# Transformer block with mixture of experts: order of exponentials, tile results and prefix sums in steps 6 to 8

**Profile.** One profiled execution on the slowest core, in us unless ns is written; L12 is line 12 of the kernel. 1 busy time (PEld: TensorE's weight loads), 2 busy tenths in 40 slices (PEclk: granted clock), 3 DMA queues, 4 the chain that ended last, 5 costly groups with the idle time before them and its releaser, 6 DMA issues.

```text
span 338.3 us, 5284 instructions
## 1 busy us (share of the span) xinstructions
PE 287.0 (85%) x1792; PEld 227.2 (67%) x1792; DVE 221.7 (66%) x713; ACT 144.8 (43%) x277; POOL 124.1 (37%) x145
## 2 busy tenths in 40 slices
PE   7999879875999899989899989999629799999900
PEld 5564554553768677767887679889626689999800
DVE  4389999978489869499853744565880735456206
ACT  3374442479443648044453564654000555333200
POOL 3201661490202030413003174454768326456730
PEclk9999999999899999999999999999957799999975
DMA  7996021000300000000000001001111412311148
GB/s 250 404 384 256 0 62 65 0 2 0 125 0 2 0 3 1 0 3 0 2 0 0 3 24 42 0 27 43 40 40 49 128 47 74 101 33 45 51 132 271
DMA packets 12202, 22.90 MB, mean 68 GB/s; under 512 B 1936, under 2 KB 6416, under 8 KB 11536
## 3 DMA queue, kind: packets, MB, share of 16 engines
q1 hardware_dynamic: 8976, 16.98, 14.4%
q0 software_dynamic: 2048, 4.25, 3.8%
q10 hardware_dynamic: 1152, 1.33, 1.1%
HBM read 13.02 MB, written 9.54 MB: 67 GB/s over the span
## 4 chain that ended last, share of the span: by engine, by line
PE 55%; DVE 14%; issue 8%; ACT 8%; POOL 7%; DMA 6%; ACTq 1%; POOLq 0%; DVEq 0%
PE ps L1304 51%; POOL line L422 3%; DMA wide<-chosen 2%; DMA wmod_sb<-in_wmod 2%; DVE qp L912 1%; PE ps L1642 1%; ACT xm L496 1%; POOL rstd L391 1%; DVE nd L929 1%; DVE phi L886 1%; ACT hid L626 1%; POOL phi L419 1%; PE ps L1326 1%; DMA phi<-line 1%; DVE kv L904 1%
## 5 line engine op out<-in xcount | busy, mean ns | idle before, releaser
L1304 PE MATMUL ps<-w_sb,hid 128*128 128x128 f32 x448 | 52.8, 276 | 0.6 <-DVE acc L1008 0.6
L1304 PEld LDWEIGHTS ps<-w_sb,hid 128*128 128x128 f32 x448 | 51.7, 192 | 1.8 <-DVE acc L1008 0.9
L626 ACT ACTIVATE hid<-ps,s_sb 128x512 f32<-128x512 f32 x56 | 37.5, 684 | 19.4 <-PE ps L1304 18.9
L1304 PE MATMUL ps<-h2h,w1h 128*128 128x512 f32 x80 | 36.5, 456 | 4.6 <-ACT hid L626 4.3
L422 POOL DMA_INDIRECT line<-h3r,dest_i x32 | 31.3, 979 | 16.0 <-issue 8.5
L1304 PE MATMUL ps<-h2l,w1h 128*128 128x512 f32 x80 | 32.1, 401 | 0.0
L1304 PE MATMUL ps<-h2h,w1l 128*128 128x512 f32 x80 | 32.0, 400 | 0.0
L1304 PE MATMUL ps<-kv,c_sb 128*128 128x512 f32 x64 | 30.4, 597 | 1.3 <-DVE qp L912 1.3
L1304 PEld LDWEIGHTS ps<-wd_sb,hid 128*128 128x128 f32 x256 | 29.7, 192 | 0.8 <-ACT hid L297 0.2
L912 DVE TENSOR_TENSOR qp<-ps,phi 128x1024 f32<-128x1024 f32 x16 | 19.5, 1218 | 16.1 <-PE ps L1304 16.1
L1304 PE MATMUL ps<-wd_sb,hid 128*128 128x128 f32 x256 | 30.0, 275 | 0.0
(11 more groups left out here) (219 smaller groups left out, 573.9 us busy)
## 6 DMA issues: line engine op xcount, KB each, us to landing
line<-wuh SPq DMA_DIRECT2D x8, 262.0 KB, 13.4
phi<-line SPq DMA_DIRECT2D x8, 262.0 KB, 2.7
wd_sb<-in_w_down SPq DMA_DIRECT2D x1, 2048.0 KB, 12.7
chosen<-wuh SPq DMA_DIRECT2D x4, 512.0 KB, 11.0
wst<-in_w_up SPq DMA_DIRECT2D x2, 1024.0 KB, 5.0
x_sb<-in_x SPq DMA_DIRECT2D x4, 256.0 KB, 7.8
wst<-in_w SPq DMA_DIRECT2D x1, 1024.0 KB, 8.7
w_sb<-in_w SPq DMA_DIRECT2D x1, 1024.0 KB, 9.4
```

The costliest lines, as they stand in the source:

```text
L626: a_.activation(hidden(e, u % FC), ps[:, B_UP[u % 2], :], ACT.Silu, bias=s_sb[:, c:c + 1]).then_inc(hid_ready, 1)
L1304: return m.matmul(o, l, r, start=start, stop=stop)
```

**Old kernel.**

- time, median of 3 runs: 340.12 us (339.88 to 344.66)
- profiled execution: time: 340.13 us
- profiled execution: span: 338.3 us
- PE, TensorE products, busy: 287.0 us (85%)
- DVE, VectorE, busy: 221.7 us (66%)
- ACT, ScalarE, busy: 144.8 us (43%)
- POOL, GpSimd, busy: 124.1 us (37%)
- share of PE in the chain that ended last: 55%

**Reference program.**

```python
x = x + conv_pointwise(x)                        # three taps, then 128 x 128
q, k, v = split(x @ w_qkv.T)                     # 16 heads of 8
q_phi, k_phi = elu(rope(q)) + 1, elu(rope(k)) + 1
kv_prefix = cumsum(k_phi[..., :, None] * v[..., None, :], axis=1)
k_prefix = cumsum(k_phi, axis=1)
attn = einsum(q_phi, kv_prefix) / (sum(q_phi * k_prefix) + 1e-6)
x = x + sigmoid(delta @ w_gate.T + b_gate) * (attn @ w_o.T)
h = layernorm(x) * ln_g + ln_b
gw = softmax(h @ w_moe_gate.T)                   # 4 experts, all of them used
ffn = sum over e of gw[e] * (silu(h @ w1[e].T + b1[e]) @ w2[e].T + b2[e])
out1 = x0 + ga * (x + ffn)
# then: layer norm, top-2 routing to 8 experts with capacity 512, gelu experts, combine
```

**Patch.** In step 6, ScalarE copies tile 5's transposed result before it evicts block 0's `h2T`, and TensorE transposes that result before block 0's transposes. The high part of an up weight that ScalarE made at the end of step 6 is made in step 7. In step 7, ScalarE's order becomes: query, high part, exponentials of block 2, exponentials of block 0's mixture weights, two silus, normalisation of block 3, result of tile 6, two silus; it was: query, normalisation, two silus, both exponentials, two silus, result. TensorE leaves out six warming products in step 7, and transposes tile 6's result between the two pairs of up products, not behind them. In step 8, TensorE computes tile 8's prefix sums before expert 0's down products, not behind them.

```diff
--- before.py
+++ after.py
@@ -708,14 +708,23 @@
                     query(s)
                     if b == 1:
                         xhat2(0)
+                        attended(s)
                     if live(b - 1):
                         h2T_evac(b - 1)
                     silus(2)
+                    if b != 1:
+                        attended(s)
+                if f == 3 and b == 1:
+                    query(s)
+                    high_part(s - 1)
+                    phi_exp(b + 1)
+                    mix_exps(b - 1)
+                    silus(0)
+                    xhat(LAST)
                     attended(s)
-                if f == 3:
+                    silus(2)
+                if f == 3 and b != 1:
                     query(s)
-                    if b + 2 == LAST:
-                        xhat(LAST)
                     silus(0)
                     if live(b - 3):
                         route_exps(b - 3)
@@ -727,7 +736,7 @@
                     attended(s)
                     if b + 2 < LAST:
                         xhat(b + 2)
-                if s < 2 * E1:
+                if s < 2 * E1 and s != BT + 2:
                     high_part(s)
             route_exps(LAST - 1)
             for e in range(E1):
@@ -1559,8 +1568,10 @@
                     attention("q")
                     if live(b - 2):
                         mix_weights_transpose(b - 2)
+                    if b == 2:
+                        attention("p")
                     downs()
-                    attention("pa")
+                    attention("a" if b == 2 else "pa")
                     if b == 0:
                         transposes(B_D, xh, xh_ready, 2, hT_ps, hT_ready)
                         warm(10, B_DN)
@@ -1601,24 +1612,25 @@
                     attention("qp")
                     if b == 1:
                         warm(14, B_DN)
+                        attention("a")
                     if live(b - 1):
                         transposes(B_D, xm, xm_ready, b, h2T_ps, h2T_ready)
                     ups(2)
                     if live(b - 3):
                         route_logits(b - 3)
                     downs()
-                    attention("a")
+                    if b != 1:
+                        attention("a")
                 if f == 3:
                     attention("qp" if b == 1 else "q")
-                    if b == 1:
-                        warm(6, B_DN)
                     if live(b - 1):
                         mix_logits(b - 1)
                     ups(0)
-                    attention("" if b == 1 else "p")
+                    attention("a" if b == 1 else "p")
                     downs()
                     ups(2)
-                    attention("a")
+                    if b != 1:
+                        attention("a")
                     if b == 0:
                         warm(10, B_DN)
             E0 = LAST * E1
```

**Effect.** The edit saved 1.5% of the run time.

The changed kernel took 335.88 us (median; 334.98 to 336.19) and the kernel before, run beside it, 340.37 us (339.88 to 344.66). The ratio is 0.9854, with a 95% interval of 0.9821 to 0.9888; it is worked out from the single runs and so is not quite the quotient of the medians, which differ by 4.49 us. The forecast was 335.4 us, in a range of 333.3 to 338.0.

A forecast was written before the change was run, and what follows sets the result against it. TensorE was taken to set the pace in steps 6 to 8, standing still for ScalarE. About 7.3 us removed, less 2.8 us of new waits, gave 4.5 us net; predicted 335.4 us, range 333.3 to 338.0.

The forecast's parts named there:

- The table loads: ScalarE, step 7: with block 2's exponentials ahead of the first silus, two of three function table loads go, 2.56 us.
- The clock: TensorE after the 3.95 us wait, granted clock 0.75 over 84 to 90 us: about 0.9 us of slow up products go.
- The feared opposite: Without warming products the clock stays low, 5 us are lost, end about 341 us; over 2% slower: chance 0.03.
- Tile 5's early result: TensorE's 1.68 us wait at tile 7's query transpose goes; 0.4 us come back as prefix 7 waits for VectorE.
- The six warming products: TensorE, step 7: leaving them out removes 0.82 us.
- The new waits: TensorE: silu about 1.3 us, block 3's transposes and expert 1 about 1.1 us, VectorE's tail 0.4 us; 2.8 us together.
- The early sums of tile 8: Step 8, sums ahead of the down products: costs TensorE nothing and ends VectorE's wait of 4.13 us.
- Lasting to the end: VectorE's later work shifts at least as far as TensorE's, so the 4.5 us were expected to last to the end.

**Why the prediction was right, and where it was off.**

The main cause: ScalarE's order in step 7. Before, it changed function tables three times there (silu, exponential, silu, 1.28 us each), and TensorE stood still for 3.95 us until the silus after the third load had freed a bank. With block 2's exponentials ahead of all four silus there is one load and that wait is 0.17 us. With the old step 7 alone put back in the changed kernel (ScalarE's order, and with it the place of one weight's high part and of TensorE's transpose of tile 6's result), the time was 339.43 us. The stretch between ScalarE's copies of tile 4's and of tile 7's result was 30.15 us, against 30.10 before and 25.80 with the whole change. Between the two pairs of silus ScalarE spent 4.73 us before, with two loads and the exponentials, and 1.58 us after, with the normalisation and the copy of a result; no run gave the two loads, the exponentials and the normalisation a share each.

The table loads. The forecast said two of three would go, 2.56 us of ScalarE. They went. The Trainium skill, "ScalarE: Activation LUTs", section "Table sets: the hidden batching unit", tells the reader to batch activations by table set; this trace agrees, with one load left of three once all four silus stood together behind the exponentials.

The clock. The forecast gave it 0.9 us. Warming products put into the idle wait of the kernel before left the wait as long as it was, raised the granted clock from 0.75 to 1.00 over 84 to 90 us, and shortened the stretch by 0.88 us. The forecast's number is near that in part by luck. The 0.75 is an average: 0.50, the lower level (1.2 GHz), from 84.05 to 86.95 us, and nearly the full clock behind. Expert 1's six up products took 2.69 us there and 1.47 us at the full clock, 1.22 us less; in that run a new wait of 0.19 us for ScalarE took a part of it. The feared opposite, a low clock because the six warming products are gone, did not come: it was 1.00 over 78 to 90 us.

Tile 5's early result. The forecast was 1.68 us less 0.4 us, so 1.28 us. With that result late again in the changed kernel the stretch was 26.85 us, 1.05 us longer. The term was a little too large: the wait for VectorE's tail of tile 6, which takes its place, was 0.62 us.

The six warming products. The forecast took their busy time, 0.82 us. Products overlap in the record, and from their first start to the next product's start there were only 0.66 us. Two kernels with the new step 7 and the late result, one with these products and one without (and with tile 8's early sums, which are worth nothing), differ by the same 0.66 us in the stretch.

The new waits. The forecast had 2.8 us; the trace has 0.62 us for VectorE's tail, 1.21 us for the silu, 0.39 + 0.17 us ahead of and behind block 3's transposes (forecast 1.1 us), and 0.66 us that were not forecast, ahead of the transpose of block 0's mixture weights: 3.05 us. Half of the forecast 1.1 us came, and the wait that was not forecast made up for the other half by luck. Removed are 1.68 + 3.95 + 0.17 (a silu wait that is gone in its old place) + 0.66 + 0.88 = 7.34 us. The balance is 4.29 us, and the stretch shows 4.30. That they agree to 0.01 us is chance: the clock's 0.88 us is from the kernel with the filled wait, and the balance counts waits alone, not the overlap of products that is lost at each of them. The forecast of 4.5 us was near because the short and the long terms nearly cancelled. Its own sum gives 340.12 - 4.5 = 335.6 us, not the 335.4 us stated; the 0.2 us change nothing in the range.

The early sums of tile 8. The forecast counted the end of VectorE's 4.13 us wait as what keeps VectorE's later work in step. The wait ended, and TensorE lost nothing by it, but the gain did not need it, and here the forecast's reasoning failed: with the sums behind the down products again, VectorE waited 3.14 us, and the kernel took the same 335.88 us. TensorE asks for tile 8's result only a step later: in the changed kernel VectorE had it at 88.58 us, and ScalarE copied it at 106.37 us. So the wait was slack, and the shift reached the end without the early sums.

Lasting to the end. The gain lasted: every copy of a result from tile 8 to tile 15 came 4.55 to 4.61 us earlier, the stretch's 4.30 and 0.29 of the start.

The parts do not add in every order. The new step 7 alone, in the kernel before, gave 2.59 us; the early result and the missing warming products added 1.71 us on top of it. Without the new step 7, and with tile 8's sums first as well, they left nothing: with the old order put back, expert 1's first product came 20.70 us after tile 4's copy, against 21.00 us before, and by tile 7's copy that was gone too. TensorE had reached the same late silus sooner, and the clock fell behind the wait all the same, to 0.59 over tile 8's four prefix products, which stood there now; they took 3.08 us, and 1.89 us in the changed kernel at the full clock.

**What to carry to other kernels.**

Where an engine's long wait ends at ScalarE, look for table loads between two functions that alternate in one step, and move the group that others don't wait for, or wait for first, to one side of the other. In this kernel a saving upstream of a wait counted only once the wait itself was gone, so price such changes together and in the order of the path. A large idle time of an engine that is ahead of its readers can be slack, as VectorE's was here: ask when its result is read before giving it a price.

**What the runs showed of the hardware.**

A tiny VectorE operation seems to be held up by GpSimd here. The changed kernel's timeline, GpSimd's split of a weight and VectorE's product that makes the mixture weights (128 x 16):

```profile
80.95 1.28 POOL L400 TENSOR_TENSOR wul<-wst,wuh 128x512 fp32r<-128x512 f32 x1 [5.16 <-ACT wuh L514]
...
81.27 1.00 DVE L1002 TENSOR_TENSOR gwp<-sm,sm_r 128x16 f32<-128x16 f32 x1
```

And the same two operations before:

```profile
84.64 0.17 DVE L993 TENSOR_TENSOR gwp<-sm,sm_r 128x16 f32<-128x16 f32 x1
...
85.24 1.87 POOL L400 TENSOR_TENSOR wul<-wst,wuh 128x512 fp32r<-128x512 f32 x1 [9.18 <-ACT wuh L514]
```

The VectorE product took 0.17 us before, where GpSimd began later, and 1.00 us after, ending at 82.27, just behind GpSimd's 82.23. TensorE waited 0.66 us for it. All four kernels with the new step 7 show a wait of 0.65 to 0.67 us at this place. The Trainium skill, "SBUF — State Buffer", section "SBUF: two separate sides", says that a VectorE operation with two inputs in SBUF and a GpSimd operation that reads SBUF exclude each other for a whole instruction; the two ends, 0.04 us apart, agree with that. It fits too that GpSimd's same operation took 1.28 us in the changed kernel and 1.87 us before, where it began while VectorE multiplied two large tiles (84.75 to 85.97). No run moved GpSimd's operation away, so the cause is read from the trace, not shown by an experiment. What limits the stretch now is no longer one engine: over 78 to 84 us VectorE is busy for 5.86 us and ScalarE for 5.75 us, and of TensorE's waits there two end with ScalarE (0.39 and 0.17 us) and the last, of 0.66 us, with VectorE.
